# Query and key parts of an attention: from per-head TensorE transposes to a round trip through DRAM

## The edit

The token-major parts are gone. TensorE transposes the fp32 keys (16 transposes of 128x128, two feature halves by eight token tiles) and each batch's fp32 queries (4 transposes) into PSUM, feature-major. ScalarE copies the high part out in bf16, VectorE takes the rest, ScalarE the middle and GpSimd the low part. Each of the six groups of rows is then written to a DRAM tensor from the part it holds (512 KB for the keys, 128 KB for a batch of queries), and one DMA reads them back with the head's rows on 96 partitions (3 MB of keys; 768 KB for each batch of queries). All these DMAs are issued by SP, in one queue with the loads of the last layer's weights (W1 ahead of them, W2 behind the keys) and the rows of the maxima. Heads are numbered in another order, which the reads of the values and the attention's output follow (not shown).

```diff
+    key_rows = nc.dram_tensor("key_rows", (6, HD, H, B * S), BF16, kind="Internal").ap()
+    query_rows = nc.dram_tensor("query_rows", (B, 6, HD, H, S), BF16, kind="Internal").ap()
...
-        parts = sbuf("parts", [P, T * H * KS], BF16)
-        krow = parts[:].rearrange("p (t h r) -> p t h r", t=T, h=H)
-        kpart = krow[:, :, :, 0:KQ].rearrange("p t h (k d) -> p t h k d", k=6)
-        qpart = parts[:, 0:2 * TB * H * KQ].rearrange("p (a t h k d) -> p a t h k d", a=2, t=TB, h=H, k=6)
-        prob = parts[:, 2 * TB * H * KQ:2 * TB * H * KQ + NPROB * 2 * (S + P)].bitcast(F32).rearrange("p (a s) -> p a s", a=NPROB)
+        prob = sbuf("prob", [P, NPROB, S + P])
+        kpart = prob[:].rearrange("p a s -> p (a s)").bitcast(BF16).rearrange("p (k c s) -> p k c s", k=3, c=C)
+        qpart = sbuf("qpart", [P, 2, 3, C, S], BF16)
+        qrest = sbuf("qrest", [P, 2, C, S])
...
-        krest = early_place(T, D)
+        krest = early_place(C, B * S)
...
+        key_ps = PS[:, 2:6, :].rearrange("p (c a) n -> p c (a n)", c=C)
+
+        def query_ps(b):
+
+            return PS[:, (0, 1, 6, 5)[b], :].rearrange("p (c s) -> p c s", c=C)
+
+        def head_at(n):
+
+            return HC * (n % C) + n // C
...
+            for part, (made, groups) in enumerate(((kh_done, (0, 3, 5)), (km_done, (1, 4)), (kl_done, (2,)))):
+                sp.wait_ge(made, C)
+                for k in groups:
+                    sp.dma_start(key_rows[k].rearrange("d (h c) s -> h d (c s)", c=C),
+                                 kpart[:, part, :, :].rearrange("p c s -> p (c s)")).then_inc(key_out, 16)
+            sp.wait_ge(rows_one, 1)
+            sp.dma_start(kst[KQ:KS, :, :], ones_rows).then_inc(ones_in, 16)
+            sp.wait_ge(key_out, 96)
+            sp.dma_start(kst[0:KQ, :, :], key_rows.rearrange("k d h s -> (k d) h s")).then_inc(key_in, 16)
...
+            def query_to_rows(b):
+
+                for part, (made, groups) in enumerate(((qh_done, (0, 1, 2)), (qm_done, (3, 4)), (ql_done, (5,)))):
+                    sp.wait_ge(made, b + 1)
+                    for k in groups:
+                        sp.dma_start(query_rows[b, k].rearrange("d (h c) s -> h d (c s)", c=C),
+                                     qpart[:, b % 2, part, :, :].rearrange("p c s -> p (c s)")).then_inc(query_out[b], 16)
+
+            def rows_to_query(b):
+
+                sp.wait_ge(query_out[b], 96)
+                if b == 2:
+                    sp.wait_ge(w3_ps, B)
+                if b >= 3:
+                    sp.wait_ge(score_ps, H * (b - 2))
+                sp.dma_start(qst[b % 3][0:KQ, :, :], query_rows[b].rearrange("k d h s -> (k d) h s")).then_inc(query_in[b], 16)
...
+            for b in range(3):
+                query_to_rows(b)
+                rows_to_query(b)
+            query_to_rows(3)
             for s in range(SLOTS):
...
+                if s == 2:
+                    rows_to_query(3)
...
-            def key_rest(n):
-                v = slice(half * n, half * (n + 1))
-                pool.wait_ge(kh_done, n + 1)
-                nc.gpsimd.tensor_tensor(heads(krest)[:, v], heads(cx[:])[:, v], kv[:, v, 0, :], ALU.subtract).then_inc(krest_done, 1)
...
+            for c in range(C):
+                pool.wait_ge(km_done, c + 1)
+                nc.gpsimd.tensor_tensor(kpart[:, 2, c, :], krest[:, c, :], kpart[:, 1, c, :], ALU.subtract).then_inc(kl_done, 1)
...
-            for n in range(2):
-                v = slice(half * n, half * (n + 1))
-                for k in (5, 3, 0):
-                    last = nc.scalar.copy(kv[:, v, k, :], heads(cx[:])[:, v])
-                last.then_inc(kh_done, 1)
...
+            for c in range(C):
+                act.wait_ge(kT_ps, c + 1)
+                nc.scalar.copy(kpart[:, 0, c, :], key_ps[:, c, :]).then_inc(kh_done, 1)
...
+            for c in range(C):
+                act.wait_ge(krest_done, c + 1)
+                nc.scalar.copy(kpart[:, 1, c, :], krest[:, c, :]).then_inc(km_done, 1)
...
             def query_high(b):
-                act.wait_ge(q_done, b + 1)
+                act.wait_ge(qT_ps, b + 1)
                 if b >= 2:
-                    act.wait_ge(qT_ps, 4 * (b - 1))
-                q = heads(tiles(xn, b)).unsqueeze(2)
-                nc.scalar.copy(qpart[:, b % 2].rearrange("p t h k d -> p (t h) k d")[:, :, 0:3, :],
-                               q.broadcast_to((P, TB * H, 3, HD))).then_inc(qh_done, 1)
+                    act.wait_ge(query_out[b - 2], 96)
+                nc.scalar.copy(qpart[:, b % 2, 0, :, :], query_ps(b)).then_inc(qh_done, 1)
 
             def query_middle(b):
                 act.wait_ge(qrest_done, b + 1)
-                q = heads(tiles(xn, b)).unsqueeze(2)
-                nc.scalar.copy(qpart[:, b % 2].rearrange("p t h k d -> p (t h) k d")[:, :, 3:5, :],
-                               q.broadcast_to((P, TB * H, 2, HD))).then_inc(qm_done, 1)
...
+            for b in range(B):
+                query_high(b)
+                if b + 1 < B:
+                    query_norm(b + 1)
+                query_middle(b)
...
+            for c in range(C):
+                dve.wait_ge(kh_done, c + 1)
+                nc.vector.tensor_tensor(krest[:, c, :], key_ps[:, c, :], kpart[:, 0, c, :], ALU.subtract).then_inc(krest_done, 1)
...
+            def query_rest(b):
+                dve.wait_ge(qh_done, b + 1)
+                if b >= 2:
+                    dve.wait_ge(ql_done, b - 1)
+                nc.vector.tensor_tensor(qrest[:, b % 2, :, :], query_ps(b), qpart[:, b % 2, 0, :, :], ALU.subtract).then_inc(qrest_done, 1)
...
-            def key_transposes(i):
-                t, half = divmod(i, 2)
-                if i == 0:
-                    pe.wait_ge(kl_done, 2)
-                    pe.wait_ge(x1_done, 2)
-                if i >= 2:
-                    key_copied(i - 1)
-                for h in range(8):
-                    last = nc.tensor.transpose(PSB[0:KS, key_bank(i), P * h:P * (h + 1)], krow[:, t, 8 * half + h, :], ident_b[:])
-                last.then_inc(kT_ps, 1)
+            def key_transposes():
+
+                pe.wait_ge(x1_done, B)
+                for c in range(C):
+                    for t in range(T):
+                        last = nc.tensor.transpose(key_ps[:, c, P * t:P * (t + 1)], cx[:, t, P * c:P * (c + 1)], ident[:])
+                    last.then_inc(kT_ps, 1)
...
+            def query_transposes(b):
+                pe.wait_ge(q_done, b + 1)
+                for c in range(C):
+                    for t in range(TB):
+                        last = nc.tensor.transpose(query_ps(b)[:, c, P * t:P * (t + 1)], xn[:, TB * b + t, P * c:P * (c + 1)], ident[:])
                 last.then_inc(qT_ps, 1)
...
-            two_keys(10)
             for b in range(B):
                 if b + 1 < B:
                     up(K0 * (b + 1))
                     up(K0 * (b + 1) + 1)
+                if b == B - 1:
+                    query_transposes(0)
                 if b == 0:
-                    two_keys(12)
+                    pe.wait_ge(krest_done, C)
                 if b >= 1:
-                    key_copied(KEYS_ROUTER)
                     mix(b - 1)
                 down(b)
-                if b == 0:
-                    two_keys(14)
-            key_copied(2 * T)
-            for i in range(4):
-                query_transposes(0, i)
+            query_transposes(1)
             mix(B - 1)
+            query_transposes(2)
...
+                if i == 0:
+                    pe.wait_ge(query_in[b], 16)
+                if n == 0:
+                    pe.wait_ge(key_in, 16)
...
+                    if s == 0 and i == 2:
+                        query_transposes(3)
```

More of the change, by code:

```diff
@@ L130, in gated_blocks @@
                         for n in range(2))
+        ones_rows = route_t[0:KQ, 4 * C * S - S:4 * C * S].bitcast(BF16)
         rt_q = sbuf("rt_q", [P, E0])
@@ L221, in gated_blocks @@
             "up_ps", "up_done", "down_ps", "z_done", "w3_ps", "x2_done"))
-        kh_done, krest_done, km_done, kl_done, vaug_done, vones_done, kT_ps, kst_done_a, kst_done_v = (sem(n) for n in (
-            "kh_done", "krest_done", "km_done", "kl_done", "vaug_done", "vones_done", "kT_ps", "kst_done_a", "kst_done_v"))
+        kT_ps, kh_done, krest_done, km_done, kl_done, vaug_done, vones_done, rows_one = (sem(n) for n in (
+            "kT_ps", "kh_done", "krest_done", "km_done", "kl_done", "vaug_done", "vones_done", "rows_one"))
+        key_out, key_in, ones_in = sem("key_out"), sem("key_in"), sem("ones_in")
+        query_out = [sem(f"query_out{b}") for b in range(B)]
+        query_in = [sem(f"query_in{b}") for b in range(B)]
         W1_high, W1_low, W2_high, W2_low, wr_split = (sem(n) for n in ("W1_high", "W1_low", "W2_high", "W2_low", "wr_split"))
-        q_done, qh_done, qrest_done, qm_done, qpart_done = (sem(n) for n in ("q_done", "qh_done", "qrest_done", "qm_done", "qpart_done"))
```

(130 more changed lines are left out.)

43 lines of the change are left out of this document (3 added, 40 removed).

## What the kernel has to compute

```python
x = x + tanh(g_xattn[0]) * fp8_quantized_matmul(layernorm(x), ctx) # + bias
x = x + tanh(g_ffn[0]) * expert_ffn(layernorm(x))       # top 2 of 8 experts per batch, then @ w3.T + b3
x = x + tanh(g_xattn[1]) * causal_attention(layernorm(x), ctx, ctx)
x = x + tanh(g_ffn[1]) * block_ffn(layernorm(x))        # 4 of 16 blocks of 64 hidden columns per token

def causal_attention(query, key, value):                 # 16 heads of 16, all fp32
    scores = einsum('bhqd,bhkd->bhqk', q, k) * 16 ** -0.5
    scores = where(causal, -inf, scores)                 # in chunks of 128 keys, with a running maximum
    return softmax(scores) @ v
```

## Baseline

| | before |
|---|---|
| median of 3 runs | 254.47 us (254.09 to 256.03) |
| span of the profiled execution | 254.3 us |
| PE, DVE, ACT, POOL busy | 182.8, 159.3, 121.1, 120.2 us |
| chain that ended last: PE, DVE, ACT, DMA, POOL | 53%, 20%, 8%, 6%, 5% |
| in the chain: L1060, key transposes | 3.6% |
| in the chain: L1144, query transposes | 2.7% |
| DMA: moved in all, mean | 8.68 MB, 34 GB/s |
| from 56 to 98 us: PE busy | 36.8 of 42 us |
| from 98 to 162 us: PE, DVE, ACT busy | 52.0, 44.9, 42.1 of 64 us |
| from 162 to 254 us: PE busy | 85.2 of 92 us |

### Its profile

The page is one execution under the profiler, slowest core; times in us unless marked ns, Lnnn a source line. Parts: engine busy times, 40 slices in busy tenths (PEclk is TensorE's granted clock), DMA queues, the critical chain, the costliest instruction groups (busy, mean ns, idle before and its releaser), DMA issues.

```text
span 254.3 us, 4468 instructions
## 1 busy us (share of the span) xinstructions
PE 182.8 (72%) x1625; PEld 144.1 (57%) x1625; DVE 159.3 (63%) x423; ACT 121.1 (48%) x191; POOL 120.2 (47%) x171
## 2 busy tenths in 40 slices
PE   0000002447989989598797789998999899999995
PEld 0000001326878868466555565677867677779784
DVE  5968999993484554887861877574844443455211
ACT  0039323654556258585975854127353655330120
POOL 8225987859504245416453252256334744360332
PEclk9999999999979999887997997999999999999999
DMA  6970040000000400000000000000010000000001
GB/s 213 346 253 1 0 165 0 0 0 0 5 0 4 166 0 1 3 0 4 3 4 3 0 3 4 3 1 1 3 37 11 0 23 0 23 1 21 23 0 41
DMA packets 5669, 8.68 MB, mean 34 GB/s; under 512 B 1617, under 2 KB 5009, under 8 KB 5265
## 3 DMA queue, kind: packets, MB, share of 16 engines
q1 hardware_dynamic: 4352, 6.83, 7.8%
q10 hardware_dynamic: 1088, 1.05, 1.2%
q0 software_dynamic: 208, 0.53, 0.9%
HBM read 7.26 MB, written 1.05 MB: 33 GB/s over the span
## 4 chain that ended last, share of the span: by engine, by line
PE 53%; DVE 20%; ACT 8%; issue 6%; DMA 6%; POOL 5%; ACTq 1%; POOLq 0%; DVEq 0%
PE PS L1278 11%; PE PS L1285 7%; DMA cx<-in_ctx 6%; PE PS L1217 4%; PE PS L1060 4%; PE PS L1105 3%; PE PS L1184 3%; DVE negm L866 3%; PE PS L1115 3%; PE PS L1144 3%; PE PS L1273 3%; PE PS L1181 3%; PE PS L1203 2%; PE PS L1125 2%; ACT parts L622 2%
## 5 line engine op out<-in xcount | busy, mean ns | idle before, releaser
L478 POOL TENSOR_TENSOR g_l<-cx,g_h 128x256 fp32r<-128x256 f32 x32 | 23.3, 732 | 36.2 <-DVE g_h L958 36.2
L622 ACT ACTIVATE parts<-PS 128x384 f32<-128x384 f32 x64 | 30.0, 492 | 20.2 <-PE PS L1204 18.5
L345 POOL TENSOR_SCALAR_AFFINE_SELECT parts<-parts 128x256 f32<-128x256 f32 x64 | 25.4, 407 | 29.0 <-ACT parts L622 28.8
L866 DVE TENSOR_REDUCE negm<-PS 128x2 f32<-128x512 f32 (+1 forms) x48 | 32.0, 687 | 10.4 <-PE PS L1184 9.8
L635 ACT ACTIVATE cx<-PS 128x256 f32<-128x256 f32 x32 | 12.3, 383 | 42.7 <-PE PS L1278 35.6
L958 DVE CAST g_h<-cx 128x256 fp32r<-128x256 f32 x32 | 9.4, 294 | 25.4 <-ACT cx L635 25.4
L370 POOL TENSOR_TENSOR rstd<-vare,half_neg 128x2 f32<-128x2 f32 x12 | 10.7, 896 | 24.0 <-DVE vare L656 24.0
L1285 PE MATMUL PS<-W_h,g_h 128*128 128x256 f32 x64 | 21.1, 330 | 1.2 <-ACT cx L635 1.1
L1278 PE MATMUL PS<-wT_h,W_h 128*128 128x256 f32 x64 | 21.4, 335 | 0.0
L1009 PE MATMUL PS<-ident_b,vaug 128*128 128x128 bf16 x16 | 2.4, 307 | 25.5 <-DVE vaug L734 25.5
L1181 PE MATMUL PS<-caus_b,ident_b 128*128 128x256 bf16 (+1 forms) x48 | 16.3, 339 | 5.9 <-DVE negm L866 5.4
(11 more groups left out here) (197 smaller groups left out, 536.4 us busy)
## 6 DMA issues: line engine op xcount, KB each, us to landing
swT_s<-in_swT SPq DMA_DIRECT2D x1, 2048.0 KB, 14.4
x<-in_W1T SPq DMA_DIRECT2D x1, 1024.0 KB, 4.7
x<-in_W2T SPq DMA_DIRECT2D x1, 1024.0 KB, 5.1
out<-x SPq DMA_DIRECT2D x8, 128.0 KB, 1.7
x<-in_x ACTq DMA_DIRECT2D x2, 256.0 KB, 4.6
x<-in_x SPq DMA_DIRECT2D x2, 256.0 KB, 4.2
cx<-in_ctx SPq DMA_DIRECT2D x2, 256.0 KB, 7.3
cx<-in_ctx ACTq DMA_DIRECT2D x2, 256.0 KB, 10.8
```

Source lines behind the costliest of these rows:

```text
L345: return nc.gpsimd.affine_select(out=ap, in_=ap, pattern=pattern, base=base, channel_multiplier=mul, compare_op=op, fill=fill)
L478: nc.gpsimd.tensor_tensor(g_l[:, m, :], gT[:, n % 2, :], g_h[:, m, :].bitcast(F32), ALU.subtract).then_inc(g_low, 1)
L622: nc.scalar.activation(prob[:, u % NPROB, :], PS[:, 3 + u % 2, 0:S + P], ACT.Exp, scale=ATT_SCALE).then_inc(exp_done, 1)
L866: nc.vector.tensor_reduce(to, PS[:, n % 2, :].rearrange("p (h k) -> p h k", k=keys), AX.X, ALU.max, negate=True).then_inc(max_done, 1)
```

## Forecast, written ahead of the run

It took a chain from ScalarE's and VectorE's preparation into TensorE and the expert layers, then small handoffs between engines in attention, as the bound. Gains 7 + 1.5 + 2 + 5.5 = 16 us, 14 kept: 240.5 us, range 233 to 249.

## On the chip

The kernel now needs 4.2% more time.

The changed kernel takes 263.91 us (263.31 to 266.54), 1.0423 times the time before, interval 1.0356 to 1.0489: slower by 9.4 us. The profiled execution's span is 264.7 us. Both profiled executions are the longest of their kernels' (266.5 us, and 256.0 before; a span is some 1.8 us shorter than the time that belongs to it), so the profiles are 10.4 us apart.

The account below looks back on a forecast made before the run.

Parts of the forecast that it names:

- The start: Before the row scores: ScalarE's casts of key parts, until 24.02, go, so everything after moves up 3 us.
- The keys' trip: Key parts through DRAM: last part leaves near 73, rows back near 87, needed at about 97, so hidden.
- Query 0: Before row scores: write about 2 us, read about 4, rows at about 97; first maximum was 104.34; gain 7 us.
- The first slots: Early attention: 1.5 us of transposes and copies between reduces, 2 of ScalarE copies, 5.5 of query 3's tail go.
- After the attention: After about 162 us in the kernel, nothing changes.
- The way to slower that was named: Transfers like 2 MB in 14.4 us: keys near 105, query 0 110 or later, about 258 us; slower 0.06.

## Looking back

### Why the prediction was wrong

It forecast 240.5 us, between 233 and 249, and gave slower a chance of 0.06; measured were 263.9 us against 254.5.

The main cause: the rows that TensorE made in place now travel, through one queue and in turn, and the score rows wait for them. Of the key rows and query rows sent and fetched, 3 MB each way for either, three quarters cost some 13 us together: with a quarter of both the kernel took 249.9 us, with all of them 263.9 (both without the wait for the ones; 0.990 and 1.040 times the kernel before on the same chip). What that edit shortened was the reads: the writes went at about a quarter of their rate (57 GB/s for 207) and took nearly as long, the last key write landing at 78.3 us for 81.2. The queries weigh more: alone through DRAM they gave 259.9 us, the keys alone 255.6, against 253.7. A second queue does not cure it: with five of each query's six writes issued by ScalarE the kernel took 263.7 us.

- The start went the way that was forecast. It was to gain 3 us from the casts that go; with the rest of the early work the router's matmuls start at 58.6 and not 64.1, 5.5 us earlier.
- The keys' trip was to be hidden: the last part sent near 73, the rows back near 87, needed at about 97. This is the first step that failed: they landed at 98.5. The last write was issued at 69.3, 3.7 us earlier than forecast, but it was done only at 81.2. These 11.9 us had no term: the 14 us from sending to having the rows back are the read of 3 MB alone, at the rate of the 1 MB load that lands in 4.7 us (223 GB/s). The read took 17.3 us, 3.3 more. It shared the engines with the W2 load, and both together ran at 214 GB/s, near the assumed rate. The writes averaged 155 GB/s over 21 us and reached about 207, with half of the DMA engines' time in use. Alone through DRAM the keys landed as late, at 98.4, and cost only 1.9 us, since the row scores there began at 104.4; beside the queries they also stand ahead of query 0 in the queue.
- Query 0 was to reach its rows at 97 by a write of about 2 us and a read of about 4. It reached them at 110.8. With the queries alone sent through DRAM, the last write and the read took 3.1 and 5.4 us, 2.5 us more than the 6 of the forecast. The later queries' trips, 9.3 and 10.7 us from one read to the next, had no term in the sum. The parts were also ready later than assumed: with a quarter of all bytes the last write was issued at 94.3, where 97 less 6 makes 91. The 7 us of gain were also 1.1 too many as counted: the 97 was the landing of the rows, the 104.34 it was compared with the first maximum, which came 1.1 us after the start of the row scores in the changed kernel. In the changed kernel the key rows and the W2 load ahead in the queue used up nearly all that the expert layer won: taking the ones' wait away brought the expert result 6.9 us forward and the row scores 0.8 us.
- The ones' wait itself, 5.1 us in front of a GELU and 12.8 us in the chain that ended last, was not foreseen, and cost nothing measurable: 263.85 us without it, 263.91 with it. It covered a later wait for the same queue.
- The first slots were to gain 9 us (1.5, 2 and 5.5). The stretch from the first row scores to the first scores grew instead, from 19.3 to 23.9 us. Of the 4.6 us, 3.3 lie between the copy of the maxima and the first scores (7.3 us for 3.9), where six issues of 0.6 us for query 3 stand ahead in the queue. Another 2.8 lie between the first maximum and that copy (15.5 us for 12.7), where a VectorE cast took 2.0 us for 0.4 and TensorE ran at a lower granted clock. The first maximum came 1.5 us sooner after the start. With a quarter of all bytes the stretch was 20.4 us. From the first scores to the last layer the gain was 3.3 us (40.5 to 37.2). That the transposes and copies there go was right, their worth was put too high.
- After the attention nothing was to change, and nothing did: from the last layer's start to the end 92.8 us both times.
- The way to slower that was named, transfers at the rate of a 2 MB load in 14.4 us with query 0 behind the keys on one queue, is what happened in kind: it put the keys at 105 and query 0 at 110 or later, for 258 us. That this rate fits is partly luck: the 2 MB load ran at the start of the kernel beside other loads, at 300 GB/s in all from 0 to 17 us, and so that its 14.4 us hold a share of theirs; the key writes had the engines to themselves and used half of their time.

Windows of the two kernels from the first row scores to the first scores show the waiting and the clock (busy us of PE, PEld, DVE, ACT, POOL; then the granted clock as a share of full speed, share of the DMA engines, GB/s). Before:

```profile
101.70:121.00 19.30, 15.07 (x128) 11.15 (x127) 15.74 (x33) 12.40 (x14) 8.37 (x6) 0.82 0.01 2
```

After:

```profile
110.80:134.70 23.90, 16.50 (x82) 8.27 (x82) 16.57 (x26) 4.29 (x4) 5.66 (x2) 0.57 0.52 157
```

TensorE runs 82 matmuls in 16.5 us where it ran 128, small transposes among them, in 15.1. The clock is granted at 0.57, near the lower of its two levels (1.2 of 2.4 GHz), after TensorE had idled 6.5 us for the rows. The 48 matmuls that put the mask before the row scores took 399 ns on average over the whole kernel, and 339 before. How much of the 9.4 us is the clock was not tried by itself. Nor is it settled what is fixed in a trip: with a quarter of all bytes the kernel is still 9.4 us above the forecast, and no run had the trips without issues and landings, or the writes on all DMA engines.

### What to carry to other kernels

A round trip through DRAM in place of on-chip reshaping is to be priced in its place in the queue: what is ahead of it, each issue, the write's landing, then the read, and for batches in turn all of that once per batch. Give the write a term of its own, and look at the outermost dimension of its access pattern: with 8 there the writes used half of the DMA engines' time, with 2 about an eighth at a quarter of the rate. Cutting bytes by cutting that dimension cuts engines too, and then says little of the bytes. If a stall stands in the chain that ended last, ask what the same resource would have held up next: 12.8 us in the chain were worth nothing once removed.

### What the runs showed of the hardware that was not expected

- Writes to DRAM kept only half of the DMA engines' time busy. The DMA view of the changed kernel from 104 to 126 us, in 40 slices (busy tenths, then GB/s):

```profile
DMA  1009179996455555530092799935455555200000
GB/s 50 4 0 119 30 223 357 298 223 184 143 192 188 194 194 192 192 129 2 0 209 30 268 298 253 270 115 173 164 194 190 192 190 181 97 28 24 15 0 0
```

  The reads run at 223 to 357 GB/s with engines at 7 to 9 tenths, the writes that follow at about 190 with 5 tenths. All writes here have an outermost dimension of 8, and 8 of 16 engines would be 0.5. The key writes, 512 KB each, had 0.51 and 207 GB/s from 66 to 76 us; with that dimension cut to 2, and 128 KB each, they had 0.14 and 57 GB/s in the same ten microseconds. That the engines used go with this dimension is concluded from these shares; no run changed it alone. SyncE issues a query's write of 128 KB each 0.6 us, which is 210 GB/s, so for the queries the issues set nearly the same pace.
- SyncE's issue of a write took 0.57 us for 128 KB from 128 partitions and 0.58 us for 32 KB from 32. Six in a row took 3.8 and 3.7 us.
- A VectorE cast of 32 columns took 0.41 us in the kernel before, 2.00 us in the changed one and 4.08 us in the run with writes on ScalarE's queue, and in both it ended only when GpSimd's 4.5 us subtraction did. The Trainium skill, SBUF — State Buffer, "Who interferes with whom", says that VectorE, in an instruction such as a cast that uses both of its port pairs, and GpSimd contend for the pair that they share, and that whichever issues first holds it for the whole instruction. The ends of the casts agree with it: 124.45 us beside 124.42 for the subtraction in the changed kernel, 125.38 beside 125.34 in the other. In that run the maxima were ready no earlier, though the reads of queries 1 and 2 had started 2.4 and 7.0 us earlier.
